# Score tiles of a fused attention block as single 512-column products, the far-side term masked per query block

## The chip, the cores and the metric

The kernel runs on one core of a Trainium2 chip. The metric is the device time of one execution in microseconds; the median of several executions counts.

## The reference

A transformer block over 16 sequences of 1024 tokens with 256 channels: adaptive layer norm, attention with 16 heads of 16 channels, a residual, and a feed-forward over the better half of the tokens. The change is in the attention scores:

```
Q = (x @ Wq.T).reshape(B, S, H, dk)
K = (x @ Wk.T).reshape(B, S, H, dk)
V = (x @ Wv.T).reshape(B, S, H, dk)
pos = jnp.arange(S)
rel_idx = jnp.clip(pos[None, :] - pos[:, None], -MAX_REL, MAX_REL) + MAX_REL   # MAX_REL = 32
rel_k = rel_k_emb[rel_idx]
rel_v = rel_v_emb[rel_idx]
scores = jnp.einsum('bihd,bjhd->bhij', Q, K) * inv_sqrt_dk
scores = scores + jnp.einsum('bihd,ijd->bhij', Q, rel_k) * inv_sqrt_dk
attn = jax.nn.softmax(scores, axis=-1)
ctx = jnp.einsum('bhij,bjhd->bihd', attn, V)
ctx = ctx + jnp.einsum('bhij,ijd->bihd', attn, rel_v)
```

The relative term is constant for keys more than 32 positions ahead of the query and for keys more than 32 behind. The kernel adds the "behind" constant to every key (it sits in the key projection) and keeps, per query, the scalar c = Q · (rel_k[last] − rel_k[first]), the far-side term, for the keys ahead. Positions near the diagonal are corrected from a table.

## The kernel before

The program has a set-up, a projection stage over the 16 sequences (`project`), a small set-up of the attention (`setup_attend`), the attention over 64 groups of 4 heads (`attend`, one group is a **step**), and the feed-forward. Each engine has its own program; they meet at semaphores. Nothing schedules them but the order in which the code is written.

**Projection.** Q and K come out of `project` as three bf16 parts each (`part1` to `part3`), whose products give close to f32 precision, and go to DRAM (`q_parts`, `k_parts`). The scalars c of 16 heads are split the same way into slot 4 of the parts and stored to rows 2 to 4 of `c_parts` (L323); rows 0 and 1 of `c_parts` are zeros, written once from the tile `zero` (L140), which GpSimd clears at the start (L153).

**Operand tiles.** `qpk` (4 buffers) and `kpk` (3 buffers) hold in partitions 0 to 95 (ROWS = 96) the paired parts of Q and K. Partitions 96 and 97 of `qpk` take the negated row maximum in two parts (M_ROWS = 98) and partitions 98 to 100 the three parts of c (C_ROWS = 101); in `kpk` these partitions are all ones, set once by GpSimd (L686). So a product over 96 rows is the plain score, one over 98 rows has the maximum subtracted, and one over 101 rows has c added as well. For a step, SyncE loads 6 pieces of `qpk` (L768), the rows from `c_parts` (L769), the values `vraw` (L779) and 6 pieces of `kpk` (L774). These loads are for the step four (Q) or three (K) ahead.

**Score tiles.** A step makes 64 pairs of tiles of 128x512, four heads by 16 tiles, with one counter `t` from 0 to 63. `score_cols(t)` makes scores of the step's own group with keys on partitions and queries in columns (product at L917); VectorE adds the near-diagonal table on the tiles that touch the diagonal (L1155), ScalarE exponentiates (L1083), and `values` multiplies by the values (L928), once in four `t`. `score_rows(t)` makes the next group's scores with queries on partitions (L903), adds near-diagonal corrections as one 128x128 and up to two 128x32 products with the identity `identb`, and VectorE takes the row maximum (`tmax`, L1118). TensorE waits before the product of `score_rows(t)` until VectorE has read the tile two before (`s_free`), and before that of `score_cols(t)` until ScalarE has read the tile three before (`exp_ok`).

Since c belongs only to keys ahead of the query, a tile that the diagonal cuts is made in pieces with different numbers of rows: in `score_rows` up to two, in `score_cols` up to three, since a piece there also ends where pairs of query blocks do (`pieces`, `whole_pairs`). Every second step also makes tables for two later groups, eight small products at a time (L876).

**The chain of a group's end.** Three tiles into a step the context of the group before goes to `ctxs`; SyncE moves its row sums to `rs` (L820), and at t = 10 VectorE inverts them (`invert`, L1137), whether they have landed or it must wait.

## Time and profile before

| | |
|---|---|
| median of 3 runs | 6568.28 us (6564.5 to 6569.17) |
| profiled execution, its own time | 6581.05 us |
| span in the profile | 6579.3 us |
| granted TensorE clock, mean | 0.949 |
| attention steps, about | 790 to 5720 us |
| step with tables / without | about 80 us / about 73 us |

The profiled execution's time is its span and 1.75 us around it. A row of a timeline gives the start of an instruction or of a run of like instructions, in steps of 10 ns. TensorE starts a product before the one before it has left the array, so what a product costs is the distance between starts, not its duration.

### The profile page before, as it was taken

What the parts mean: (1) busy time and instruction counts of PE and PEld (TensorE: products, weight loads), DVE (VectorE), ACT (ScalarE), POOL (GpSimd) and SP (SyncE); (2) the same over time, 40 slices, a digit from 0 to 9 for tenths busy, and PEclk for the clock granted to TensorE, in tenths of its full rate; (3) what the DMA queues carried; (4) which work ended last, traced back from release to release, by engine and by line L of the source; (5) the groups of instructions that cost most, each with busy time, mean ns of one, the idle gap of its engine ahead of it and who ended that gap; (6) DMA issues with size and microseconds to landing.
All of it is one profiled execution on the core that took longest, in us unless ns stands there. A gap on an engine that the chain in (4) does not pass through costs nothing. (4 is left out here: it accounts for less than half of the span.)

```text
span 6579.3 us, 164066 instructions
## 1 busy us (share of the span) xinstructions
PE 5981.0 (91%) x67980; PEld 3204.0 (49%) x67980; DVE 4328.4 (66%) x9393; ACT 3313.1 (50%) x5811; POOL 1251.9 (19%) x1295
## 2 busy tenths in 40 slices
PE   5777599999999999999999999999999999679887
PEld 2344255555455454454555554555555455345554
DVE  4555466666666676666766666666676666378885
ACT  2344165565555555555565555555555555422222
POOL 2333111111111111111111111111111111124343
PEclk7889599999999999999999999999999999889998
DMA  3344322222222222222222122222222221124443
GB/s 100 135 148 143 65 33 36 35 35 39 43 35 38 35 36 35 35 37 44 40 35 36 35 35 35 35 46 36 38 37 35 35 38 29 46 101 128 141 128 102
DMA packets 283094, 377.79 MB, mean 57 GB/s; under 512 B 131103, under 2 KB 218369, under 8 KB 269573
## 3 DMA queue, kind: packets, MB, share of 16 engines
q1 hardware_dynamic: 270084, 342.40, 24.1%
q0 software_dynamic: 12288, 25.21, 1.6%
q8 instruction: 521, 8.54, 0.6%
q14 instruction: 201, 1.64, 0.1%
HBM read 244.04 MB, written 129.62 MB: 57 GB/s over the span
## 5 line engine op out<-in xcount | busy, mean ns | idle before, releaser
L1118 DVE TENSOR_REDUCE tmax<-pp 128x1 f32<-128x512 f32 x4096 | 2770.7, 685 | 718.8 <-PE pp L903 657.6
L1083 ACT ACTIVATE prob<-pp 128x512 f32<-128x512 f32 x4096 | 2382.2, 598 | 1222.9 <-DVE pp L1155 774.7
L917 PE MATMUL pp<-qpk,kpk 98*128 98x512 bf16 (+5 forms) x6656 | 1653.7, 311 | 39.4 <-PEq L992 16.5
L903 PE MATMUL pp<-kpk,qpk 96*128 96x512 bf16 (+7 forms) x5632 | 1609.9, 330 | 43.1 <-DVE tmax L1118 20.9
L1155 DVE TENSOR_TENSOR pp<-pp,dt 128x160 f32<-128x160 f32 (+2 forms) x2560 | 797.3, 312 | 711.1 <-PE pp L917 695.7
L1195 POOL COPY dt<-prob 128x768 f32<-128x768 f32 (+2 forms) x640 | 433.1, 677 | 4190.6 <-PE pp L928 4190.6
L928 PE MATMUL pp<-prob,vs 128*17 128x512 f32 (+3 forms) x11264 | 1086.0, 486 | 7.6 <-PEq L1013 6.1
L917 PEld LDWEIGHTS pp<-qpk,kpk 98*128 98x128 bf16 (+1 forms) x6656 | 558.9, 100 | 830.5 <-ACT prob L1083 518.9
L903 PE MATMUL pp<-identb,dt 128*32 128x32 bf16 (+1 forms) x5632 | 806.4, 203 | 0.0
L903 PEld LDWEIGHTS pp<-kpk,qpk 96*128 96x128 bf16 (+1 forms) x5632 | 531.4, 100 | 495.1 <-DVE tmax L1118 324.4
L903 PEld LDWEIGHTS pp<-identb,dt 128*32 128x32 bf16 (+1 forms) x5632 | 447.9, 96 | 657.3 <-issue 545.1
L943 PE MATMUL pp<-dt,rvt 128*16 128x32 f32 x16384 | 526.7, 244 | 51.8 <-issue 51.6
L943 PEld LDWEIGHTS pp<-dt,rvt 128*16 128x16 f32 x16384 | 493.8, 107 | 114.3 <-issue 114.0
L876 PE MATMUL pp<-qpk,rkp 96*128 96x64 bf16 x6144 | 478.1, 234 | 56.1 <-PEq L866 40.7
L946 PE MATMUL pp<-dt,rvt 128*16 128x28 f32 x4096 | 513.0, 244 | 15.7 <-issue 15.5
L948 PE MATMUL pp<-dt,rvt 128*16 128x28 f32 x4096 | 509.3, 242 | 4.5 <-issue 4.4
L1048 ACT ACTIVATE dt<-pp 128x512 f32<-128x512 f32 (+1 forms) x768 | 443.2, 577 | 103.9 <-PE pp L876 95.2
L876 PEld LDWEIGHTS pp<-qpk,rkp 96*128 96x128 bf16 x6144 | 367.9, 111 | 129.9 <-issue 41.0
L1101 ACT ACTIVATE ctxs<-pp 128x512 f32<-128x512 f32 x128 | 77.8, 608 | 685.8 <-PE pp L948 685.8
L948 PEld LDWEIGHTS pp<-dt,rvt 128*16 128x16 f32 x4096 | 370.7, 118 | 11.6 <-issue 11.3
L946 PEld LDWEIGHTS pp<-dt,rvt 128*16 128x16 f32 x4096 | 354.8, 115 | 13.8 <-issue 13.7
L928 PEld LDWEIGHTS pp<-prob,vs 128*17 128x17 f32 x11264 | 266.4, 116 | 172.4 <-issue 150.7
(143 smaller groups left out, 4794.2 us busy)
## 6 DMA issues: line engine op xcount, KB each, us to landing
qpk<-q_parts SPq DMA_DIRECT2D x384, 128.0 KB
kpk<-k_parts SPq DMA_DIRECT2D x384, 128.0 KB, 7.3
xin<-in_L_attn_x_dram SPq DMA_DIRECT2D x32, 1024.0 KB, 5.8
rb<-recip_by_head SPq DMA_DIRECT2D x256, 128.0 KB, 2.7
q_parts<-part SPq DMA_DIRECT2D x96, 256.0 KB, 2.2
k_parts<-part SPq DMA_DIRECT2D x96, 256.0 KB, 2.3
v_by_block<-vout SPq DMA_DIRECT2D x128, 128.0 KB, 1.7
rb<-v_by_block SPq DMA_DIRECT2D x64, 256.0 KB, 7.2
```

Of the source, the lines that this page charges most:

```text
L876: mm = pe.matmul(out[:, k], w["rkp"][0:ROWS, at:at + P], q[:, a], start=True, stop=True)
L903: mm = pe.matmul(o, l, r, start=(n == 0), stop=(n == len(mms) - 1), skip_group_check=True)
L917: mm = pe.matmul(to, kpk[0:rows, b3, at:at + P], queries(qpk[0:rows, b4], h, lo, hi), start=(n == 0), stop=True, skip_group_check=True)
L928: mm = pe.matmul(ctxT[32 * h:32 * h + DK + 1, lo:hi], vs[:, b2, jb, :, far * HB + h], prob[:, q % RING * HB + h, lo - c * CH:hi - c * CH], ...
L943: pe.matmul(out[32 * q:32 * q + DK], w["rvt"][:, XW - 1 - x], win[:, :, :, x], start=True, stop=(0 < q < 3), skip_group_check=True)
L946: pe.matmul(out[0:DK, :, 1:NB], w["rvt"][:, XW - 1 - x], win[:, :, 0:NB - 1, x], start=False, stop=True, skip_group_check=True)
L948: mm = pe.matmul(out[96:96 + DK, :, 0:NB - 1], w["rvt"][:, XW - 1 - a], win[:, :, 1:NB, a], start=False, stop=True, skip_group_check=True)
L1048: act.activation(to[:, :, j0:j1, x0:x0 + XF], src[:, :, i0:i0 + j1 - j0, :], ACT.Copy).then_inc(dt_ok, 1)
L1083: act.activation(prob[:, q % RING * HB + t % HB], bank(ST_BANKS[t % 3]), ACT.Exp, scale=SCALE).then_inc(exp_ok, 1)
L1118: v.tensor_reduce(tmax[:, t // NC, t % NC:t % NC + 1], bank(S_BANKS[t % 2]), AX, ALU.max).then_inc(s_free, 1)
L1155: v.tensor_tensor(cols, cols, dt[:, i % Q_BUFS, h, jb, x0:x0 + hi - lo], ALU.add).then_inc(added, 1)
L1195: pool.tensor_copy(dt[:, b4, :, jb, x0:x0 + hi - lo], prob[:, s0:s0 + HB, lo - c * CH:hi - c * CH]).then_inc(pool_step, 1)
```

## The change

Every score tile becomes one product of 512 columns. On the query side the three parts of c are stored in 12 rows: row `n*4 + j` holds part n, but only in the columns of query block j of each half (BLOCKS = 4 blocks of 128 in a half of 512), zero elsewhere. On the key side two groups of 12 rows say where they count: group M_ROWS to D_ROWS (98 to 109) has for block j ones at the keys of blocks after j, group D_ROWS to C_ROWS (110 to 121) has ones at blocks up to j. `rows_for` picks: 110 rows where query and key half are the same (only keys ahead get c), 122 where all keys lie ahead (the two groups add up to ones everywhere), 98 where none does.

In `project` the scalars' parts go to a new tile `cmask` of 16 partitions by 24576 bf16, cleared once by GpSimd, and three stores per sequence carry four rows each. In `setup_attend` GpSimd sets ones in one buffer of `kpk` in place of three, seven DMAs clear parts of it from the zeros in `c_parts`, and two DMAs copy it to the other buffers. A step loads 14 and 12 rows of `c_parts` in two DMAs in place of 5 rows in one.

```diff
@@ constants
+BLOCKS = 4
+CM = 3 * BLOCKS
 M_ROWS = ROWS + 2
-C_ROWS = ROWS + 5
+D_ROWS = M_ROWS + CM
+C_ROWS = D_ROWS + CM
@@ setup_project
-            sp.wait_ge(zero_ok, 2)
+            sp.wait_ge(zero_ok, 3)
...
             pool.memset(zero[:], 0.0).then_inc(zero_ok, 1)
+            pool.memset(w["cmask"][:], 0.0).then_inc(zero_ok, 1)
@@ project
-                for n, part in enumerate((part1, part2, part3)):
-                    sp.dma_start(dr["c"][2 + n, bass.ds(b * H, H)], part[0:H, p, 4]).then_inc(parts_out[p], 16)
+                for n in range(3):
+                    rows = dr["c"][2 + n * BLOCKS:2 + (n + 1) * BLOCKS, bass.ds(b * H, H)]
+                    sp.dma_start(rows.rearrange("j r s -> r j s"), w["cmask"][:, p, n]).then_inc(parts_out[p], 16)
@@ setup_attend
+            sp.wait_ge(pool_step, 1)
+            cleared = 0
+            for base, spans in ((M_ROWS, [(j, 0, j + 1) for j in range(BLOCKS)]),
+                                (D_ROWS, [(j, j + 1, BLOCKS) for j in range(BLOCKS - 1)])):
+                for j, lo, hi in spans:
+                    rows = w["kpk"][base + j:base + CM:BLOCKS, 0].rearrange("r (n t) -> r n t", t=BLOCKS * P)
+                    none = bass.AP(dr["c"].tensor, 0, [[0, CM // BLOCKS], [0, HB * NC], [1, (hi - lo) * P]])
+                    sp.dma_start(rows[:, :, lo * P:hi * P], none).then_inc(marked, 16)
+                    cleared += 16
+            sp.wait_ge(marked, cleared)
+            for b in range(1, K_BUFS):
+                sp.dma_start(w["kpk"][ROWS:C_ROWS, b], w["kpk"][ROWS:C_ROWS, 0]).then_inc(marked, 16)
             sp.wait_ge(split, 1)
...
             sp.wait_ge(packed, 16 * len(K_PARTS))
+            sp.wait_ge(marked, cleared + 16 * (K_BUFS - 1))
...
-            for b in range(K_BUFS):
-                pool.memset(w["kpk"][ROWS:C_ROWS, b], 1.0).then_inc(pool_step, 1)
+            pool.memset(w["kpk"][ROWS:C_ROWS, 0], 1.0).then_inc(pool_step, 1)
@@ attend, load_q
-            sp.dma_start(qpk[ROWS:C_ROWS, b4], dr["c"][:, bass.ds(g * HB, HB)].rearrange("r h t -> r (h t)")).then_inc(q_in[b4], 16)
+            for at, n in ((ROWS, 0), (D_ROWS, 2)):
+                sp.dma_start(qpk[at:at + 2 + CM - n, b4],
+                             dr["c"][n:, bass.ds(g * HB, HB)].rearrange("r h t -> r (h t)")).then_inc(q_in[b4], 16)
@@ attend, score_rows
-                for j in range(2):
-                    lo, hi = (c * CH, min((c + 1) * CH, (ib + 1) * P)) if j == 0 else (max(c * CH, (ib + 1) * P), (c + 1) * CH)
-                    rows = (ROWS, C_ROWS)[j]
-                    if lo < hi:
-                        mms.append((out[:, lo - c * CH:hi - c * CH], queries(qpk[0:rows, b4], h, ib * P, ib * P + P),
-                                    kpk[0:rows, b3, h * S + lo:h * S + hi]))
+                rows = rows_for(ib // BLOCKS, c)
+                mms.append((out, block_of(qpk[0:rows, b4], h, ib), kpk[0:rows, b3, h * S + c * CH:h * S + (c + 1) * CH]))
@@ attend, score_cols
-                parts = [(far, *part) for far, lo, hi in pieces(jb, c) for part in whole_pairs(lo, hi)]
-                for n, (far, lo, hi) in enumerate(parts):
-                    rows = C_ROWS if far else M_ROWS
...
+                rows = rows_for(c, jb // BLOCKS)
+                mm = pe.matmul(out.rearrange("p (n o a) -> p n o a", a=P, o=2), kpk[0:rows, b3, at:at + P],
+                               by_pairs(qpk[0:rows, b4, h * S + c * CH:h * S + (c + 1) * CH]), start=True, stop=True)
```

On TensorE, the place is the first step's tiles from t = 8 to t = 10, the first whose key block lies past the first block; `pp<-qpk,kpk` is `score_cols`, `pp<-kpk,qpk` is `score_rows`. Before:

```order
L917 MATMUL pp<-qpk,kpk 128x128 x2
L917 MATMUL pp<-qpk,kpk 128x256
L903 MATMUL pp<-kpk,qpk 128x512
L903 MATMUL pp<-identb,dt 32x32
L917 MATMUL pp<-qpk,kpk 128x128 x2
L917 MATMUL pp<-qpk,kpk 128x256
L903 MATMUL pp<-kpk,qpk 128x128
L903 MATMUL pp<-kpk,qpk 128x384
L903 MATMUL pp<-identb,dt 128x128
L903 MATMUL pp<-identb,dt 32x32
```

The same place in the changed kernel:

```order
L922 MATMUL pp<-qpk,kpk 128x512
L913 MATMUL pp<-kpk,qpk 128x512
L913 MATMUL pp<-identb,dt 32x32
L922 MATMUL pp<-qpk,kpk 128x512
L913 MATMUL pp<-kpk,qpk 128x512
L913 MATMUL pp<-identb,dt 128x128
L913 MATMUL pp<-identb,dt 32x32
```

Three pieces of a `score_cols` tile and two of a `score_rows` tile have become one each; the products with the identity stand where they stood.

On SyncE's queue, the place is one step's loads. Before:

```order
L768 DMA qpk<-q_parts 16x4096 x4
L769 ISA
L769 DMA qpk<-c_parts 5x4096
L779 ISA
L779 DMA rb<-v_by_block 128x8x64
```

In the changed kernel:

```order
L780 DMA qpk<-q_parts 16x4096 x4
L782 ISA
L782 DMA qpk<-c_parts 14x4096
L782 ISA
L782 DMA qpk<-c_parts 12x4096
```

One DMA of 5 rows has become two with 26 rows together, ahead of the same loads of values and keys.

## Rows read from the trace of the kernel before

**Rows 1.** The page: busy time by engine, share of the span, instructions
```profile
PE 5981.0 (91%) x67980; PEld 3204.0 (49%) x67980; DVE 4328.4 (66%) x9393; ACT 3313.1 (50%) x5811; POOL 1251.9 (19%) x1295
...
PEclk7889599999999999999999999999999999889998
```

**Rows 2.** Busy time by window: attention steps, and the loads before them
```profile
3000.00:4000.00 1000.00, 967.82 (x12989) 508.44 (x12987) 673.70 (x1386) 576.29 (x1021) 145.33 (x167) 0.98 0.23 37
...
700.00:708.00 8.00, 0.00 (x0) 0.00 (x0) 0.00 (x0) 0.00 (x0) 0.00 (x0) 0.50 1.06 140
```

**Rows 3.** The page's groups of instructions: the two score products and their weight loads
```profile
L917 PE MATMUL pp<-qpk,kpk 98*128 98x512 bf16 (+5 forms) x6656 | 1653.7, 311 | 39.4 <-PEq L992 16.5
L903 PE MATMUL pp<-kpk,qpk 96*128 96x512 bf16 (+7 forms) x5632 | 1609.9, 330 | 43.1 <-DVE tmax L1118 20.9
...
L903 PEld LDWEIGHTS pp<-kpk,qpk 96*128 96x128 bf16 (+1 forms) x5632 | 531.4, 100 | 495.1 <-DVE tmax L1118 324.4
```

**Rows 4.** TensorE's timeline (start us, us, engine, line, operation), start of the stretch
```profile
1000.05 0.41 PE L917 MATMUL pp<-qpk,kpk 101*128 101x256 bf16 x2
1000.30 0.38 PE L903 MATMUL pp<-kpk,qpk 96*128 96x512 bf16 x1
1000.52 0.34 PE L903 MATMUL pp<-identb,dt 128*128 128x128 bf16 x2
...
1001.92 0.39 PE L903 MATMUL pp<-kpk,qpk 96*128 96x128 bf16 x2
1002.15 0.34 PE L903 MATMUL pp<-identb,dt 128*128 128x128 bf16 x2
```

**Rows 5.** The same timeline, end of the stretch
```profile
5393.98 0.40 PE L917 MATMUL pp<-qpk,kpk 98*128 98x512 bf16 x1
5394.22 0.38 PE L903 MATMUL pp<-kpk,qpk 101*128 101x512 bf16 x1
5394.44 0.39 PE L917 MATMUL pp<-qpk,kpk 98*128 98x512 bf16 x1
5394.84 0.39 PE L903 MATMUL pp<-kpk,qpk 96*128 96x512 bf16 x1
...
5398.32 0.41 PE L917 MATMUL pp<-qpk,kpk 101*128 101x128 bf16 x3
5398.56 0.38 PE L903 MATMUL pp<-kpk,qpk 96*128 96x512 bf16 x1
```

**Rows 6.** Who waited for whom: us in total, times, longest
```profile
PEld pp L903 <- DVE tmax L1118: 324.4, 740, 0.8
...
DVE rs L1137 <- DVEq L1136: 27.6, 3, 26.9
```

**Rows 7.** Timeline of the first set-up, GpSimd, VectorE and SyncE's queue
```profile
1.51 6.91 POOL L153 MEMSET zero<- 64x8192 bf16 x1
...
17.31 2.03 DVE L203 COPY wqT<-pt 128x64 f32<-128x64 f32 x8 [2.78 <-PE pt L169]
...
29.93 0.18 DVE L215 TENSOR_SCALAR cth<-cth 128x32 f32<-128x32 f32 x1
...
47.05 0.38 SPq L142 DMA_DIRECT2D mod_row<-modr  x1
```

**Rows 8.** Timeline of the attention's set-up
```profile
674.03 10.41 POOL L686 MEMSET kpk<- 5x4096 bf16 x3 [9.39 <-POOLq L239]
...
682.50 1.99 DVE L702 TENSOR_SCALAR tab<-rkT 16x65 f32<-16x65 f32 x1
...
687.20 3.79 SPq L680 DMA_DIRECT2D rkp<-tabp  x6
```

**Rows 9.** First product of the attention, and SyncE and VectorE in one step
```profile
708.14 0.62 PE L876 MATMUL pp<-qpk,rkp 96*128 96x64 bf16 x8 [40.66 <-PEq L866]
...
3053.37 0.61 SPq L820 DMA_DIRECT2D rs<-ctxs  x1
...
3058.66 0.34 DVE L1137 RECIPROCAL rs<-rs 128x32 f32<-128x32 f32 x1
```

**Rows 10.** The page's DMA issues: KB each, median us to landing
```profile
v_by_block<-vout SPq DMA_DIRECT2D x128, 128.0 KB, 1.7
```

More of the change, by code:

```diff
@@ L71, in scratch @@
         k=t("k_parts", [3, B * NG * DK, HB * S], BF16),
-        c=t("c_parts", [5, B * NG * HB, S], BF16),
+        c=t("c_parts", [2 + CM, B * NG * HB, S], BF16),
         v=t("v_by_block", [NB, P, B * NG * DK * HB]),
@@ L254, in project @@
         hT = sb("hT", [P, 2, KT, S])
-        part1 = sb("part1", [P, 2, 5, S], BF16)
-        part2 = sb("part2", [P, 2, 5, S], BF16)
-        part3 = sb("part3", [P, 2, 5, S], BF16)
+        part1 = sb("part1", [P, 2, 4, S], BF16)
+        part2 = sb("part2", [P, 2, 4, S], BF16)
+        part3 = sb("part3", [P, 2, 4, S], BF16)
         RESTS = 4
@@ L284, in project, with columns @@
         STORES = 3 * (QK // 2) + 3
-        def columns(part, f, p):
-            rows, col = (P if f < QK else H), f % NC * CH
-            cols = part[0:rows, p, f // 2, col:col + CH]
-            return cols if QK // 2 <= f < QK else by_pairs(cols)
+        def columns(n, f, p):
+            col = f % NC * CH
+            if f < QK:
+                cols = (part1, part2, part3)[n][:, p, f // 2, col:col + CH]
+                return cols if f >= QK // 2 else by_pairs(cols)
+            rows = w["cmask"][:, p, n]
+            return bass.AP(rows.tensor, rows.offset + col, [rows.ap[0], [2 * S + PAIR, 2], [S + 1, 2], [2, P]])
         def as_columns(ap, f):
@@ L385, in step @@
                         v.wait_ge(rest_free, f - RESTS + 1)
-                    first = columns(part1, f, p)
+                    first = columns(0, f, p)
                     if QK // 2 <= f < QK:
@@ L431, in step @@
                     pool.wait_ge(part2_ok, f + 1)
-                    pool.tensor_tensor(columns(part3, f, p), as_columns(rest[0:rows, f % RESTS], f), columns(part2, f, p),
+                    pool.tensor_tensor(columns(2, f, p), as_columns(rest[0:rows, f % RESTS], f), columns(1, f, p),
                                        ALU.subtract).then_inc(pool_step, 1)
@@ L463, in split @@
                 act.wait_ge(qkc_full, f + 1)
-                out, src = columns(part1, f, p), as_columns(bank(f)[0:rows, :], f)
+                out, src = columns(0, f, p), as_columns(bank(f)[0:rows, :], f)
                 if QK // 2 <= f < QK:
@@ L473, in split_again @@
                 act.sem_inc(ps_free, 1)
-                act.activation(columns(part2, f, p), as_columns(rest[0:rows, f % RESTS], f), ACT.Copy
+                act.activation(columns(1, f, p), as_columns(rest[0:rows, f % RESTS], f), ACT.Copy
                                ).then_inc(part2_ok, 1)
@@ L607, in pieces, with rows_for, block_of @@
     return found
-def whole_pairs(lo, hi):
-    cuts = [lo, hi]
-    for cut in (-(-lo // PAIR) * PAIR, hi // PAIR * PAIR):
-        if lo < cut < hi:
-            cuts.append(cut)
-    cuts = sorted(set(cuts))
-    return list(zip(cuts, cuts[1:]))
-def queries(ap, h, lo, hi):
-    at = h * S + lo // PAIR * PAIR
-    if hi - lo == P:
-        o = lo // P % 2
-        return ap[:, at + o:at + PAIR:2]
-    return by_pairs(ap[:, at:at + hi - lo])
+def rows_for(query_half, key_half):
+    if query_half == key_half:
+        return D_ROWS
+    return C_ROWS if query_half < key_half else M_ROWS
+def block_of(ap, h, jb):
+    at = h * S + jb // 2 * PAIR
+    return ap[:, at + jb % 2:at + PAIR:2]
 NEAR = [(jb, c) for jb in range(NB) for c in range(NC) if window(jb, c)]
@@ L910, in score_cols @@
                 at = h * S + jb * P
-                parts = [(far, *part) for far, lo, hi in pieces(jb, c) for part in whole_pairs(lo, hi)]
-                for n, (far, lo, hi) in enumerate(parts):
-                    rows = C_ROWS if far else M_ROWS
-                    to = out[:, lo - c * CH:hi - c * CH]
-                    if hi - lo > P:
-                        to = to.rearrange("p (n o a) -> p n o a", a=P, o=2)
-                    mm = pe.matmul(to, kpk[0:rows, b3, at:at + P], queries(qpk[0:rows, b4], h, lo, hi),
-                                   start=(n == 0), stop=True, skip_group_check=True)
+                rows = rows_for(c, jb // BLOCKS)
+                mm = pe.matmul(out.rearrange("p (n o a) -> p n o a", a=P, o=2), kpk[0:rows, b3, at:at + P],
+                               by_pairs(qpk[0:rows, b4, h * S + c * CH:h * S + (c + 1) * CH]), start=True, stop=True)
                 mm.then_inc(st_win if WIN[t // HB] else st_plain, 1)
```

9 lines of the change are left out of this document (5 added, 4 removed).

## The prediction

> **What bounds the kernel now.** I read the busy times first. TensorE is busy 91% of the span, VectorE 66%, ScalarE 50% [rows 1]. The change acts in the attention steps, so the next view is a window inside them: in 1000 us TensorE is busy 968 us, VectorE 674, ScalarE 576, at a granted clock of 0.98, that is nearly always at the 2.4 GHz level [rows 2]. So the steps go at TensorE's pace, and what shortens TensorE's stream there shortens the kernel, unless another engine is waited for at that very place.
>
> The third view, the groups of instructions, tempts to a wrong sum. The products at L917 and L903 together are busy 3263 us, and each has a weight load of 100 ns [rows 3]. But a product's duration overlaps the next one. The view that decides is TensorE's timeline, where the cost of a tile is the distance from its first product's start to the start of what comes next.
>
> **Counts.** A step has 64 tiles of each kind. L917 has 6656 products, 104 a step, and L903 has 5632 of them, 88 a step [rows 3]. After the change each has 64. Removed are 40 + 24 = 64 products and weight loads per step, 4096 in all, of 67980 [rows 1]. The number of columns streamed stays the same; no product with the identity, no table and no value product changes.
>
> **What a removed product is worth.** I took the tiles between 1000 and 5400 us, 57 steps, and averaged the distance from a tile's first score product to the next instruction of another kind, over the tiles without a wait and at full clock (within 25 ns above the lower quartile of their form). The first and last such tiles are in [rows 4, 5].
> - `score_cols`, to the following L903: one product of 512 columns takes 239 ns (2280 tiles; 5393.98 to 5394.22 in [rows 5]). Three products of 128, 128, 256 take 244.3 ns (456 tiles; 5398.32 to 5398.56), three in the order 256, 128, 128 take 245.7 (456), two of 256 take 246.1 (453; 1000.05 to 1000.30 in [rows 4]). Each form occurs 8 times a step: 8 x (5.2 + 6.6 + 7.0) = 150 ns a step.
> - `score_rows`, to the product with the identity that follows: 128 + 384 columns take 223.4 ns (456 tiles; 1001.92 to 1002.15 in [rows 4]), 256 + 256 take 229.9, 384 + 128 take 223.8. One product of 512 ahead of the identity takes 224.0 (1000.30 to 1000.52), but 218.1 ahead of L917 (5394.22 to 5394.44 in [rows 5]). It is not shown how much of the 6 ns between these two belongs to the change from 96 rows to 128; a tile of 110 rows could lose it. Against 224.0 the gain is 8 x (-0.6 + 5.9 - 0.2) = 41 ns a step, against 218.1 it is 182. I take the middle, 112.
>
> Together 262 ns a step, 4 ns for each removed product. Both ends: 191 and 332 ns. Over 64 steps that is 16.8 us, from 12.2 to 21.2. An outer bound is the 10 ns in which the rows are given: 4096 x 10 ns = 41 us.
>
> The Trainium skill, "TensorE: Matmul & The Clock Gate", section "Wait — 56ns, not 53.3ns?", puts a fixed cost of about 2.5 ns on each matmul at the full clock whatever its size. By it the 4096 products are worth 10 us, as an estimate; the rows above give more for `score_cols`, 3.8 ns each, and leave both values open for `score_rows`.
>
> **More rows.** The products go from 96, 98 and 101 rows to 98, 110 and 122. In [rows 4, 5] a tile of 96 rows and one of 101 rows keep the same distance, 0.22 us (1000.30 and 5394.22), and their weight loads take 100 ns alike. I cost it at nothing.
>
> **What is swallowed.** TensorE's weight load at L903 waited for VectorE's maximum of the tile two before 740 times, 11.6 a step [rows 6]; an example is the start at 5394.84, 0.40 us after the L917 at 5394.44 [rows 5], where 0.24 is the free distance. At such a place time that TensorE saved in the two tiles before only lengthens the wait. Two tiles hold 2/64 of 262 ns, 8 ns; 11.6 such places swallow 95 ns of 262. That leaves 167 ns a step, **10.7 us**.
>
> **The first set-up.** GpSimd clears 24576 more elements a partition. By the row of `zero`, 8192 elements in 6.91 us [rows 7], that is 20.7 us, from 8.4 to 29.1. SyncE waits for it with the store of `c_parts`' zeros, and behind that store stands L142, which waits for VectorE until 47.05 anyway [rows 7]: nothing, with 18 us of cover. VectorE runs beside it. Whether GpSimd can hold VectorE up is seen at L702: 65 elements took 1.99 us and ended as GpSimd's memset at L686 did (684.44), while L215, the same operation on 32 elements, took 0.18 [rows 7, 8]. Here the copies at L203 read PSUM, take 0.25 us for 64 elements, and no memset stood beside them in this trace. The first of the kind of L702 is L215 at 29.93, after the memset's end [rows 7, 8]. I take nothing; if all VectorE work had to wait, it would be 29.1 - 17.3 = 11.8 us.
>
> The Trainium skill, "SBUF — State Buffer", says that GpSimd and a two-port operation of VectorE exclude each other for a whole instruction. L702's 1.99 us agree with it.
>
> **The projection.** The three stores per sequence carry 128 KB in place of 32; they are waited for two sequences later. Element counts on the engines stay. Nothing.
>
> **The attention's set-up.** GpSimd's memset is one of 3.5 us in place of three, so L702 is not held: 1.99 - 0.2 = 1.8 us less before L680 [rows 8]. SyncE issues seven clearing DMAs from 677.5 on, waits for them and issues two copies; at L680's 0.63 us an issue (3.79 for 6) and the 1.7 us to land of a 128 KB store [rows 8, 10] that ends near 677.5 + 4.4 + 1.7 + 1.3 = 684.9, just before VectorE releases L680 at about 685.4. The copies can land behind L680's own 3.8 us of issues. Gain 1.8 us; if they land late, a loss of up to 3.
>
> **The first loads.** Before the first product at 708.14 SyncE has two loads of Q outstanding [rows 9], and the DMA engines are full, 140 GB/s at a share of 1.06 [rows 2]. Each now carries 26 rows of 8 KB in place of 5, together 344 KB more: **+2.5 us**.
>
> **The loads in a step.** 172 KB more is 1.2 us on the engines. Q is wanted more than a step later, so they themselves are hidden. But `rs` (L820) is issued while they run, and VectorE wants it at t = 10, 5.3 us later (3053.37 to 3058.66 [rows 9]). VectorE waited there measurably only 3 times [rows 6]. I take a few late ones, 0.5 us in all.
>
> **Sum.** -10.7 - 1.8 + 2.5 + 0.5 = -9.5 us, about -10. The profiled execution took 6581.05 (span 6579.3 and 1.75), so its like would take 6571; the median of the runs shown lies 12.8 us lower, 6568.28, and I predict **6558 us** for it, -0.15%.
>
> A measurement of this kernel tells about 0.2%, 13.1 us, from no change. My forecast lies inside that, close to its edge.
>
> **Rivals.**
> - **Faster, below 6555.2.** The waits at L903 shift instead of swallowing, and whole tiles keep 218 ns ahead of the identity: the 21.2 us pass whole, less 1.2 us of set-ups and loads (-1.8 + 2.5 + 0.5), -20, 6548. For it: TensorE's 97% busy share [rows 2]. Against it: 740 waits. Chance 0.37.
> - **No gain.** The 64 tiles' pace is set by VectorE's and ScalarE's chain oftener than the waits tell, or the 11.8 us of the first set-up are real: -10 + 11.8, 6570. It is the case in which the change doesn't do what it says. VectorE at 67% busy speaks against the first, the absence of such a pair in the trace leaves the second open. Chance 0.10.
> - **Slower, above 6581.4.** One mechanism: `rs` lands after t = 10. The loads end 1.2 us later, L820's packets stand behind them, VectorE stalls at L1137, and the tiles of TensorE with it. At the full 1.2 us in each of 64 steps this costs 77 us, 6635; it decides from (13.1 + 10) / 64 = 0.36 us a step on; at 0.5 us a step it gives 6590. For it: only 5.3 us lie between issue and use. Against it: 3 waits in the whole trace. Chance 0.13.
> - **The forecast**, a gain of 4 to 13 us. Chance 0.40.
>
> **Range.** The forecast's own range is 6555 to 6564. Taking in the faster case to nearly twice the full saving (6538) and the no-gain case with room for run to run differences up to 6580, I leave out about 2 in 10. Chances: faster 0.37, same 0.40 + 0.10 = 0.50, slower 0.13.
>
> **What would show it.** In the changed kernel L922 and L913 have 4096 products each; an L922 of 512 columns stands 0.24 us ahead of L913, an L913 tile 0.22 ahead of L922. If these distances were above 0.25 at 110 or 122 rows, more rows cost something, and I am wrong at that step. A step with tables shortens by about 0.25 us, one without by less. L702 takes 0.2 us, the first product of the attention starts within 2 us of 708. VectorE's waits at the reciprocal stay few; if they sum to over 10 us, the slower rival is at work. If VectorE's copies at the start of the program stretch to about 29 us, GpSimd holds them.

## The result: 0.25% slower, where 0.15% faster was forecast

The changed kernel took 6584.19 us (median of 10 runs, 6578.31 to 6590.92) against 6568.0 us for the kernel before on the same chip (10 runs, 6562.01 to 6578.1). The ratio is 1.0025, with a 95% interval of 1.0017 to 1.0034: 16 us more. The forecast was 6558 us, range 6538 to 6580. One execution of the kernel before in a later run (e12) took 9855 us and is left out of its ratio.

The page of the changed kernel, its busy times, answers [rows 1]:

```profile
PE 5939.4 (90%) x63884; PEld 2890.8 (44%) x63884; DVE 4327.0 (66%) x9393; ACT 3309.7 (50%) x5811; POOL 1265.6 (19%) x1294
```

4096 products are gone, and TensorE is busy 42 us less. So the edit did to the instructions what it says. The groups of the two score products, for [rows 3]:

```profile
L922 PE MATMUL pp<-qpk,kpk 110*128 110x512 bf16 (+2 forms) x4096 | 1635.0, 400 | 36.0 <-PEq L997 20.3
L913 PE MATMUL pp<-kpk,qpk 110*128 110x512 bf16 (+2 forms) x4096 | 1588.0, 388 | 47.1 <-DVE tmax L1123 24.8
...
L913 PEld LDWEIGHTS pp<-kpk,qpk 110*128 110x128 bf16 (+2 forms) x4096 | 415.8, 102 | 490.6 <-DVE tmax L1123 436.4
```

The attention did get shorter. Each step turns its row maxima with a small product, `turn_max`; the window from the first to the last of them holds 63 steps. First in the kernel before, then in the changed one (columns as in [rows 2]):

```profile
792.60:5644.60 4852.00, 4707.83 (x62679) 2456.47 (x62680) 3296.62 (x6803) 2805.99 (x4962) 709.83 (x816) 0.98 0.22 36
```

```profile
830.10:5647.20 4817.10, 4672.63 (x58646) 2151.25 (x58646) 3296.73 (x6803) 2804.62 (x4962) 709.79 (x816) 0.99 0.23 38
```

It takes 35 us less, but it begins 37.5 us later. The profiled execution of the kernel before took 13 us more than the median and that of the changed kernel 0.1, so the 35 us are likely more than the medians would show. The loss therefore lies before the attention. The last V copy of the projection starts at 670.0 us before and 706.2 after: 36 us for 16 sequences. One sequence shows where. VectorE's timeline (start, duration, then in brackets the idle time before it and who ended it), before and after:

```profile
299.52 1.08 DVE L402 COPY vout<-ps 128x512 f32<-128x512 f32 x1 [4.04 <-DVEq L399]
300.98 1.06 DVE L402 COPY vout<-ps 128x512 f32<-128x512 f32 x1 [0.38 <-DVEq L399]
303.49 1.07 DVE L402 COPY vout<-ps 128x512 f32<-128x512 f32 x1 [1.45 <-DVEq L399]
304.94 1.07 DVE L402 COPY vout<-ps 128x512 f32<-128x512 f32 x1 [0.38 <-DVEq L399]
...
313.67 2.71 DVE L355 BATCH_NORM_STATS2 stats<-xin 128x6 f32<-128x256 f32 x8 [0.69 <-DVEq L353]
```

```profile
308.91 1.07 DVE L410 COPY vout<-ps 128x512 f32<-128x512 f32 x1 [4.06 <-DVEq L407]
310.36 1.07 DVE L410 COPY vout<-ps 128x512 f32<-128x512 f32 x1 [0.38 <-DVEq L407]
315.46 1.07 DVE L410 COPY vout<-ps 128x512 f32<-128x512 f32 x1 [4.03 <-DVEq L407]
316.91 1.07 DVE L410 COPY vout<-ps 128x512 f32<-128x512 f32 x1 [0.38 <-DVEq L407]
...
325.61 2.71 DVE L363 BATCH_NORM_STATS2 stats<-xin 128x6 f32<-128x256 f32 x8 [0.67 <-DVEq L361]
```

There are four V copies a sequence and two V buffers. The third copy writes into the buffer that the first filled, and waits until both stores of that buffer have landed. That wait, 1.45 us before, is 4.03 us now. SyncE's queue shows what stands ahead of those stores:

```profile
299.50 1.34 SPq L323 DMA_DIRECT2D c_parts<-part  x3
301.08 6.08 SPq L328 DMA_DIRECT2D v_by_block<-vout  x8
307.90 0.41 SPq L297 DMA_DIRECT2D xin<-in_L_attn_x_dram  x1
```

```profile
308.88 1.40 SPq L331 DMA_DIRECT2D c_parts<-cmask  x3
310.52 8.61 SPq L336 DMA_DIRECT2D v_by_block<-vout  x8
319.87 0.41 SPq L304 DMA_DIRECT2D xin<-in_L_attn_x_dram  x1
```

The three c stores of 128 KB are issued just ahead of the V stores. For the first V stores of this sequence, two answers of the trace, three stores before and then two after: issues with their durations in ns (min/median/max), and the time from issue to landing in us.

```profile
L328 SPq DMA_DIRECT2D v_by_block<-vout x3: 332/350/351, 301.1 to 302.4; - x3
...
DMA to landing us min/median/max: 1.7/1.7/1.8
```

```profile
L336 SPq DMA_DIRECT2D v_by_block<-vout x2: 1071/1107/1143, 310.5 to 311.8; - x2
...
DMA to landing us min/median/max: 3.6/3.8/4.1
```

They take 3.6 to 4.1 us to land instead of 1.7, and each holds SyncE 1.1 us instead of 0.35. The page's medians over all DMAs, for [rows 10], hide most of this, because two of eight V stores are hit hard and the others little:

```profile
v_by_block<-vout SPq DMA_DIRECT2D x128, 128.0 KB, 2.3
...
c_parts<-cmask SPq DMA_DIRECT2D x48, 128.0 KB, 3.7
```

### The profile page after: what moved, and what is told of

It reads as the page before. It is cut to its first block and busy times, and to the rows that moved or that the text cites. A ratio compares the mean times of both kernels' runs of the same rounds, so it can differ in the third digit from the quotient of the medians.

```text
span 6582.6 us, 156043 instructions
## 1 busy us (share of the span) xinstructions
PE 5939.4 (90%) x63884; PEld 2890.8 (44%) x63884; DVE 4327.0 (66%) x9393; ACT 3309.7 (50%) x5811; POOL 1265.6 (19%) x1294
## 5 line engine op out<-in xcount | busy, mean ns | idle before, releaser
L922 PE MATMUL pp<-qpk,kpk 110*128 110x512 bf16 (+2 forms) x4096 | 1635.0, 400 | 36.0 <-PEq L997 20.3
L913 PE MATMUL pp<-kpk,qpk 110*128 110x512 bf16 (+2 forms) x4096 | 1588.0, 388 | 47.1 <-DVE tmax L1123 24.8
L913 PEld LDWEIGHTS pp<-identb,dt 128*32 128x32 bf16 (+1 forms) x5632 | 445.2, 95 | 948.8 <-issue 781.9
L913 PE MATMUL pp<-identb,dt 128*32 128x32 bf16 (+1 forms) x5632 | 804.5, 202 | 3.6 <-issue 3.6
L922 PEld LDWEIGHTS pp<-qpk,kpk 110*128 110x128 bf16 (+2 forms) x4096 | 407.2, 100 | 803.4 <-ACT prob L1088 511.0
L913 PEld LDWEIGHTS pp<-kpk,qpk 110*128 110x128 bf16 (+2 forms) x4096 | 415.8, 102 | 490.6 <-DVE tmax L1123 436.4
```

The source lines that it names most:

```text
L913: mm = pe.matmul(o, l, r, start=(n == 0), stop=(n == len(mms) - 1), skip_group_check=True)
L922: mm = pe.matmul(out.rearrange("p (n o a) -> p n o a", a=P, o=2), kpk[0:rows, b3, at:at + P], by_pairs(qpk[0:rows, b4, h * S + c * CH:h * ...
```

## The experiments

Each is compared with the kernel before on its own chip. The period of the projection splits into three parts that can be read in VectorE's timeline: from the first V copy to the fourth, from there to the first `bn_stats` of the next norm, and from there to the next V copy. Some names are needed: ScalarE rounds a product to bf16 (`part`), VectorE subtracts that from the product (`rest`), so that the next part can be made from what remains; the norm is VectorE's work on the next sequence's x, and the **turns** are TensorE's transposes of the result. Here are means over eight sequences of each profile, with the start of the last V copy and the ratio:

| kernel | V copies | to bn_stats | to next V copy | period | last V copy | ratio [95%] |
|---|---|---|---|---|---|---|
| before | 5.5 | 8.3 | 23.8 | 37.6 | 670.0 | 1 |
| changed | 8.0 | 8.4 | 23.8 | 40.2 | 706.2 | 1.0025 [1.0017, 1.0034] |
| e1 stores only | 8.0 | 8.4 | 23.8 | 40.2 | 705.7 | 1.0065 [1.0051, 1.0079] |
| e2 attention only | 5.5 | 8.5 | 23.8 | 37.7 | 669.7 | 0.9968 [0.9957, 0.9978] |
| e3 V stores first | 5.3 | 12.8 | 23.8 | 41.9 | 727.9 | 1.0075 [1.0061, 1.0088] |
| e4 4 V buffers | 4.3 | 9.3 | 23.8 | 37.4 | 663.6 | 0.9965 [0.9951, 0.9978] |
| e7 before, 4 V buffers | 4.3 | 8.3 | 23.8 | 36.5 | 650.3 | 0.9973 [0.9964, 0.9983] |
| e8 as e4, early hand-over | 4.3 | 9.3 | 23.8 | 37.4 | 664.6 | 0.9964 [0.9951, 0.9977] |
| e9 x ahead | 8.0 | 7.7 | 23.8 | 39.5 | 697.2 | 1.0014 [1.0005, 1.0023] |
| e10 before, x ahead | 5.5 | 7.7 | 23.8 | 37.0 | 655.6 | 0.9992 [0.9983, 1.0] |
| e11 x ahead, 4 V buffers | 4.3 | 8.4 | 23.8 | 36.6 | 649.9 | 0.9944 [0.9931, 0.9957] |
| e13 spread | 6.5 | 8.5 | 23.9 | 38.9 | 685.4 | 0.9999 [0.999, 1.0008] |
| e14 before, wide stores spread | 6.5 | 8.2 | 23.8 | 38.5 | 680.9 | 1.0035 [1.0021, 1.0048] |
| e15 spread, 4 V buffers, x ahead | 4.3 | 7.7 | 23.8 | 35.9 | 641.1 | 0.9934 [0.992, 0.9948] |

The third column is the same in all within 0.1 us. Single last V copies are less exact than periods: in a second profile of the kernel before (e12) the period is 37.6 again, but the last V copy starts at 665.3, 4.7 us earlier. The loss of the change is the first column, 2.5 us a sequence.

**e1: the stores alone.** The kernel before, with each c store widened to the changed kernel's 128 KB.

```diff
-                    sp.dma_start(dr["c"][2 + n, bass.ds(b * H, H)], part[0:H, p, 4])
+                    rows = dr["c"][2 + n * BLOCKS:2 + (n + 1) * BLOCKS, bass.ds(b * H, H)]
+                    sp.dma_start(rows.rearrange("j r s -> r j s"), part[0:H, p, 4:5].broadcast_to([H, BLOCKS, S]))
```

> The kernel before, with the three stores of the far-side scalars per sequence widened from 32 to 128 KB, as in the changed kernel (each row stored four times; the attention reads five of the fourteen rows). Theory Q (queue): the stores of V stand behind the wider stores, land later, and VectorE waits for its two V buffers; the projection's period goes from 37.7 to about 40.1 us, +36 us in the projection, the whole 0.45 to 0.6% slower than the kernel before, attention steps as before. Rival M (masking tile): it is the new tile's write patterns on ScalarE, VectorE and GpSimd that cost the time; then this kernel stays within 0.1% of the kernel before.

The attention reads five of the fourteen stored rows, so its far-side term isn't the right one; the counts and sizes are those of the kernel before.

Measured: 6617.18 us, 43 us more by the ratio (34 to 52), a little more than expected. The period is that of the changed kernel to 0.1 us, and the last V copy is 0.5 us from it. The projection's loss comes from the stores, with nothing of the attention changed.

**e2: the attention alone.** The changed kernel's attention and its set-up, with the projection, the 32 KB stores and the first set-up of the kernel before. The 14 and 12 rows that a step loads on the query side are copies of one row of zeros, so the far-side term is left out of the scores.

```diff
-                             dr["c"][n:, bass.ds(g * HB, HB)].rearrange("r h t -> r (h t)"))
+                row = dr["c"][0:1, bass.ds(g * HB, HB)].rearrange("r h t -> r (h t)")
+                sp.dma_start(qpk[at:at + 2 + CM - n, b4], row.broadcast_to([2 + CM - n, HB * S]))
```

> The changed attention (single 512-column products, 98/110/122 rows, 26 rows loaded) with the projection of the kernel before; the 26 rows of the far-side term are read from a row of zeros, so that term is left out. Theory S (steady): the tiles save what their starts show, about 8 us, and starts of steps at the low clock come and go by chance; 0.1 to 0.2% faster than the kernel before. Theory W (whole): the 35 us by which the attention was shorter in the two profiles are the change's; 0.5% faster. The measured +16 us and the 36 us lost in the projection leave room for about 20: 0.3% faster.

Measured: 6557.22 us, 0.32% or 21 us less (14 to 28). That is what was expected. The two halves sum to +22 us, the change measures +16: they are the whole of it within the intervals.

**e3: the V stores ahead of the c stores** (the changed kernel, the two blocks of SyncE's program exchanged).

> The changed kernel with one move: SyncE issues the eight stores of V before the three of the far-side scalars. Theory Q: the stores of V land in 1.7 us again, the projection's period returns to 37.7 us or a little below (the kernel before had 1.05 us of the same wait); 36 to 45 us less than the changed kernel, so 0.3 to 0.4% below the kernel before. Rival B (bytes): the 0.3 MB more per sequence slow every transfer, the share of the DMA engines went from 0.41 to 0.46; then the period stays at 39.5 to 40 us.

```profile
320.51 6.08 SPq L331 DMA_DIRECT2D v_by_block<-vout  x8
326.85 1.40 SPq L337 DMA_DIRECT2D c_parts<-cmask  x3
328.99 0.58 SPq L304 DMA_DIRECT2D xin<-in_L_attn_x_dram  x1
```

```profile
337.10 2.70 DVE L363 BATCH_NORM_STATS2 stats<-xin 128x6 f32<-128x256 f32 x8 [1.97 <-DVEq L361]
```

Measured: 6624.58 us, slower still, where 0.3 to 0.4% faster than the kernel before was expected. The V copies lost their wait (5.3 us, the kernel before's 5.5), so what stands ahead of the V stores is what delayed them. But the second column grew by 4.4 us. The c stores now stand ahead of the load of x and of `mcol`, SyncE's last issues in a sequence: these end 6.7 us after the fourth V copy in place of 3.8, and x lands 12.7 us after it in place of 8.2 (means over the eight sequences). The load of x is issued at 328.99 and its norm begins 8.1 us later, against 5.7 in the changed kernel (319.87 to 325.61). So the c stores' work moved from one wait to another, and the second one costs more. What VectorE waits for there, besides x, is told under e8.

**e4: four V buffers** (the changed kernel, `vout` and its semaphores 4 in place of 2), **and e7**, the same edit in the kernel before.

```diff
-        vout = sb("vout", [P, 2, 2, NG, DK, HB])
+        vout = sb("vout", [P, 4, 2, NG, DK, HB])
...
-                    v.wait_ge(v_out[f % 2], 32)
+                    v.wait_ge(v_out[f % 4], 32)
```

> The changed kernel with four V buffers in place of two, stores in the same order as in the changed kernel. Theory Q: VectorE waits for no V buffer any more, the wait of some 3.9 us at the third copy goes, and the period falls to 36.5 to 37.7 us, as with the stores of V first or better. Rival B: the stores of V land late as before, but the period stays near 40 us because x, Q and K are late too.

```profile
296.93 1.08 DVE L410 COPY vout<-ps 128x512 f32<-128x512 f32 x1 [3.54 <-DVEq L407]
298.39 1.09 DVE L410 COPY vout<-ps 128x512 f32<-128x512 f32 x1 [0.38 <-DVEq L407]
299.86 1.06 DVE L410 COPY vout<-ps 128x512 f32<-128x512 f32 x1 [0.38 <-PE ps L543]
301.30 1.06 DVE L410 COPY vout<-ps 128x512 f32<-128x512 f32 x1 [0.38 <-DVEq L407]
```

Measured: 6551.48 us, 0.9965, with the period in the expected range. The copies run 1.46 us apart, and the kernel is 0.6% faster than the changed one. The store itself is as slow as it was (3.5 to 4.1 us); nobody waits for it.

> The kernel before with four V buffers in place of two. Its third V copy waited 1.05 us a sequence. If the V buffers are in the projection's cycle, the period falls from 37.7 to about 36.9 us, 10 to 13 us less, 0.15 to 0.2% faster. If something else sets the cycle there (SyncE's queue, x), it stays at 37.7: no change.

Measured: 6547.82 us, 0.9973, 18 us less where 10 to 13 were expected. The kernel before also had 1.1 us of this wait. Between e7 and e4 the period still differs by 0.9 us, in the second column: with wide c stores SyncE is through with its V stores and loads 0.7 us later after the fourth copy (4.5 us in place of 3.8).

**e8: as e4, and the part buffers handed over before the V stores.**

> The changed kernel with four V buffers, and SyncE hands the next sequence's part buffers to ScalarE right after the far-side stores, ahead of the eight stores of V and the load of x, in place of behind them. If SyncE's in-order queue is in the cycle, as the run with the stores of V first suggests (its period rose to 41.8 us with the far-side stores at the end), the period falls from 37.3 by the time of the V stores and the x load that ScalarE no longer waits for, up to 5 us a sequence: 33 to 36 us, 0.6 to 1% faster than the kernel before. Rival: TensorE's and VectorE's own work sets the period of 37.3; then no change against four V buffers alone (0.35% faster than before).

Here SyncE hands the part buffers to ScalarE ahead of the V stores; in the other kernels it does so behind its last issue, the load of `mcol`. In the kernel before, the place looks like this:

```profile
308.49 0.44 SPq L298 DMA_DIRECT2D mcol<-mod_col  x1
309.31 1.33 ACT L468 ACTIVATE part<-ps 128x512 bf16<-128x512 f32 x2 [6.95 <-ACTq L479]
310.08 1.29 DVE L391 TENSOR_TENSOR rest<-ps,part 128x512 f32<-128x512 f32 x2 [4.08 <-ACT part L468]
```

And in e8, where the fourth V copy starts at 301.96 and the issue of `mcol` at 306.22:

```profile
305.78 0.69 DVE L404 TENSOR_TENSOR rest<-ps,part 128x512 f32<-128x512 f32 x1 [2.75 <-ACT part L481]
...
311.31 2.71 DVE L368 BATCH_NORM_STATS2 stats<-xin 128x6 f32<-128x256 f32 x8 [1.12 <-DVEq L366]
```

Measured: 0.9964, every column as in e4, so the expected 0.6 to 1% didn't come. But the hand-over is waited for. In all sixteen other profiles ScalarE's first `part` of a sequence starts 0.37 to 0.38 us after the issue of `mcol` ends (means over eight sequences), and VectorE's first `rest` waits for it: 3.9 us in the kernel before, 4.6 in e4, 6.8 in e3. In e8 that wait falls to 1.9 us, and what was gained is waited for at the norm, which stands idle 2.0 us in place of e4's 0.7 until x has landed.

**e9, e10, e11: x one sequence further ahead.** By then I held that the period is a cycle through SyncE's queue, with the load of x in it.

```diff
-                    load(sp, b + 1, 1 - p)
+                    load(sp, b + 2, p)
```

> The changed kernel with SyncE's load of x issued one sequence further ahead: the load of sequence b + 2 stands where the load of b + 1 stood, so no x load stands behind the stores of the sequence that the norm waits for. The three c stores stay at 128 KB, and there are 2 V buffers. Theory Q (the period of the projection is a cycle through SyncE's queue: V copies, V stores, x load, bn_stats, turns, V products): the wait of the turns (8.46 us of each 40.1 in the changed kernel) goes, the period falls from 40.1 to 31 to 34 us, and the whole kernel to 6450 to 6500 us. Rival W (the wait of the V copies for free V buffers sets the period, the late x load only follows it): the period stays at 37 us or above, and the time at 6530 us or above. The attention is the changed kernel's (mean step 76.4 to 76.6 us).

> The kernel before with the same load of x one sequence further ahead, c stores of 32 KB. Theory Q: once no x load stands behind the stores, their width costs little: the period is within 1 us of that of the changed kernel with x ahead (31 to 34 us), against 37.7 now, and the time 6460 to 6510 us. Rival W: the period stays 36 us or above, and 2 us or more below the changed kernel with x ahead, since the V copies still wait for landed stores. If both periods fall but stay 2 us or more apart, both mechanisms are at work: the cycle through the x load, and the V copies that wait behind wide c stores.

> The changed kernel with the load of x one sequence further ahead and with 4 V buffers in place of 2, so both candidates for the wait are taken away. Theory Q: the period is 30 to 33 us, near TensorE's busy time of 29 us in one period, and at most 2 us below the kernel with x ahead alone; the time 6440 to 6490 us, the fastest of all. Rival W: the period stays near the 37.3 us of 4 V buffers alone, and the time near 6540 us: then the engines' own hand-overs set it.

Measured: 1.0014, 0.9992, 0.9944. Theory Q's forecasts fell, and rival W's came true. Without any wait for x the period of e9 is 39.5 us, not 31 to 34. The load of x is 0.7 us of the period in either kernel, and 0.9 with four V buffers (9.3 to 8.4). The row of the turns' wait, 8.46 us, had misled me: TensorE waits there for VectorE's norm, and the norm stands on VectorE behind the V copies and the first `rest` operations of the next sequence. The V copies' wait for landed stores, rival W, stands. SyncE's queue isn't out of the cycle by that, since VectorE needs two things from it before the norm: x, and the hand-over of the part buffers ahead of the first `rest`. e9 to e11 moved x and left the hand-over (the first `rest` waits 3.9 us in e9 as before), e8 moved the hand-over and left x. No run moved both, so how far the period would fall then isn't shown; e8's 2.0 us of waiting for x are an estimate of what it would gain over e4.

**e12: the kernel before once more.**

> The kernel before once more, unchanged, for two measures of chance: its ratio to itself should be 1.000 within 0.001. If the first 16 steps of attention reach the full clock earlier in the changed kernel by what its tiles are, this profile has again 23 or more of 64 steps that start at the low granted clock, and a mean step of 76.9 us or more; if that differs between executions of one kernel whatever the tiles are, it may have 14 to 20 and a mean step of 76.4 to 76.7 us.

Measured: ratio 1.0002 [0.9993, 1.001]; 23 steps have a stretch at the low granted clock in their first 25 us, and the mean step is 77.05 us. These are the values expected if the tiles decide. It is used under the attention, below.

**e13, e14, e15: the same bytes from other partitions.** What was open is why three stores of 128 KB hold the queue so long. In the changed kernel the 192 packets of 2 KB of a sequence's c stores take 306 ns each and last from 0.8 to 5.4 us after the first V copy; the 1 KB packets of the V stores take 46 ns. The stretch of the c stores, in windows, first in the changed kernel, then in e13 (the last three columns are the granted clock, the DMA engines' busy share and GB/s):

```profile
309.70:312.70 3.00, 1.47 (x9) 1.07 (x7) 1.35 (x2) 0.78 (x1) 0.00 (x0) 1.00 0.94 104
```

```profile
305.10:307.40 2.30, 0.77 (x6) 0.46 (x4) 1.06 (x1) 0.78 (x1) 0.00 (x0) 1.00 0.72 193
```

The 16 DMA engines are 94% busy and move 104 GB/s. The c stores read partitions 0 to 15, one for each head; the V stores read 128. In e13 the far-side term is made on every eighth partition, in e14 the stores of e1 read every eighth partition of another tile, and e15 adds e11's two edits to e13.

```diff
-                    sp.dma_start(rows.rearrange("j r s -> r j s"), w["cmask"][:, p, n])
+                    sp.dma_start(rows.rearrange("j r s -> r j s"), w["cmask"][0:P:P // H, p, n])
```

> The changed kernel with the far-side term held by every eighth SBUF partition (0, 8, ... 120) in place of partitions 0 to 15; the same 128 KB go out in each c store, with the same packets of 2 KB, and the product that makes the term has 128 output rows, 112 of them of zeros. In the changed kernel the packets of the c stores take about 300 ns each and about 100 KB land in a microsecond, while the 1 KB packets of the V stores, read from 128 partitions, take 47 ns and 250 to 330 KB land in one. Theory S (reading from 16 neighbouring partitions is what makes the c stores slow, and the V stores that are issued behind them wait for it): the packets get faster by a third or more, c stores land in 3 us or less (3.7 now), the first V stores in 3 us or less (3.6 to 4.1 now), the V copies take 6.8 us or less in place of 8.0, the period is 39 us or less and the kernel 0.998 of the kernel before, give or take 0.002. The Trainium skill, SBUF - State Buffer, section on the DMA port swizzle, has partitions 0 to 15 reach 4 of 16 ports, and every eighth partition 8 of them; by it the rate doubles. Rival P (packets of 2 KB, or the bytes alone, set the pace): packets still take 280 ns or more, the period stays at 40 us and the ratio at 1.002 to 1.004.

```profile
303.85 2.11 SPq L332 DMA_DIRECT2D c_parts<-cmask  x3
306.20 6.31 SPq L337 DMA_DIRECT2D v_by_block<-vout  x8
```

```profile
303.87 1.08 DVE L411 COPY vout<-ps 128x512 f32<-128x512 f32 x1 [4.03 <-DVEq L408]
305.33 1.06 DVE L411 COPY vout<-ps 128x512 f32<-128x512 f32 x1 [0.38 <-DVEq L408]
308.84 1.07 DVE L411 COPY vout<-ps 128x512 f32<-128x512 f32 x1 [2.45 <-DVEq L408]
```

Measured: 6565.18 us, ratio 0.9999: the whole kernel is as fast as the kernel before. The projection still has a period 1.3 us longer (38.9 against 37.6), which the attention makes up. The same number of packets of the same size take 123 ns each, 0.40 of the time, and the c stores are done after 2.3 us in place of 4.6. They land in 2.4 us, the first V stores in 1.8 to 2.0, and the third copy waits 2.45 us.

> The kernel of e1 (the kernel before with c stores widened to 128 KB) with one difference: the stores read 16 partitions that lie 8 apart, of the part of the first queries, in place of partitions 0 to 15 of the far-side part; the far-side term in the scores is therefore other data. e1 had a period of 40.1 us and a ratio of 1.0065. Theory S: period 39 us or less, ratio 1.001 to 1.004. Rival P: period 40.1 us and ratio 1.005 to 1.008, as in e1.

Measured: 1.0035 against e1's 1.0065, period 38.5 against 40.2, packets 123 ns against 297. It differs from e1 in the partitions read, and in the data that they hold, and in nothing else on this path (its far-side term, too, isn't the right one), so theory S stands and rival P falls. The Trainium skill, "SBUF — State Buffer", section "Door 1: The DMA port swizzle (why `[64,N]` ≈ `[32,N]`)", says that DMA bandwidth depends on how many of 16 ports the partitions reach. By its map, partitions 0 to 15 reach 4 ports, a quarter of its 436 GB/s, which is 109 GB/s as an estimate, and every eighth partition reaches 8, for which the same estimate gives 218 GB/s. The windows' 104 and 193 GB/s lie near these, at 0.95 and 0.89; of the 193, 22 belong to the V stores.

> The changed kernel with the three edits together: far-side term on every eighth partition, 4 V buffers, and the load of x one sequence further ahead. With 4 V buffers the V copies don't wait for stores, so the spread is worth little on top: the period is 36.4 us, as with the other two edits alone (36.6), and the time within 0.1% of theirs (0.9944 of the kernel before). If the period falls below 36 us, the DMA engines held something else that the theory doesn't name.

Measured: 6523.19 us, ratio 0.9934, the fastest of all and 0.9% faster than the changed kernel. The period is 35.9 us, under the 36.4 expected and under the 36 that was to mean something else is at work. It is the second column (8.4 in e11, 7.7 here): SyncE's last issue ends 3.8 us after the fourth copy in place of 4.5, and the hand-over and the first `rest` come 0.7 us earlier with it.

**e5 and e6: one kind of tile back in pieces** in the changed kernel, `score_cols` in e5 and `score_rows` in e6, with the products cut as in the kernel before, at 98 and 122 rows.

> The changed kernel with the score_cols tiles in pieces again (2560 products more, 98 and 122 rows), score_rows tiles whole. The two profiles of the old attention have steps of 77.02 us and 23 to 26 starts of steps at the low clock, the four of the new one 76.5 and 14 to 19. Steady theory: the pieces cost what their starts showed, 150 ns a step at most, so 3 to 10 us over the changed kernel, and the low-clock starts have nothing to do with pieces. Clock theory: pieces of a step's first tiles bring the low-clock starts back; 20 or more of them, steps near 77.0 us, 20 to 30 us over the changed kernel.

> The changed kernel with the score_rows tiles in pieces again (1536 products more), score_cols tiles whole. Steady theory: 41 to 182 ns a step, 2 to 10 us over the changed kernel, low-clock starts stay at 14 to 19. Clock theory: as for the other half, part of the 20 to 30 us comes back here, and the two halves together make up the difference.

Measured: 1.0056 [1.0043, 1.0069] and 1.0044 [1.003, 1.0059], against 1.0025 of the changed kernel: about 0.3% and 0.2%, 20 and 12 us. Either cut alone gives back part of the attention's gain. The profiles show less of it: mean steps of 76.58 and 76.50 us, where the changed kernel has 76.46, so 7.5 and 2.6 us over 63 steps, which is what the steady theory forecast. The clock theory asked for steps near 77.0 us in e5; that fell. The time at the low clock within the attention is 102 us in e5 and 77 in e6.

## Why the prediction was wrong, step by step

**The projection: this step failed.** It read: "The three stores per sequence carry 128 KB in place of 32; they are waited for two sequences later. Element counts on the engines stay. Nothing." It is true that nobody waits soon for the c stores themselves. The step left out who stands behind them on the same queue. The V stores do, and VectorE waits for those in the same sequence. [Rows 10] had the V store's 1.7 us, and the wait of the third copy, 1.45 us, could be seen in the trace, so each us of delay there had to come out whole. Measured: 2.5 us in each of 15 periods, 37.5 us; 36.2 by the last V copy, shown by e1 from the one side and by e2, e4 and e13 from the other. With +36 in place of 0 the sum would have been +27 us, slower. That the kernel measured only +16 is due to a second error, the other way, in the next step.

**What a removed product is worth: right in the steady steps, the whole three times too small.** For the tiles that can be compared between 1000 and 5400 us, one L922 of 512 columns ahead of L913 takes 238.7 to 239.2 ns at 98, 110 and 122 rows (239 foretold), and an L913 of 122 rows ahead of L922 218.1 ns (218 foretold). Ahead of the identity a tile of 110 rows takes 220.1 ns, between my two bounds, 218.1 and 224.0. Two such distances:

```profile
5397.62 0.40 PE L922 MATMUL pp<-qpk,kpk 98*128 98x512 bf16 x1
5397.86 0.38 PE L913 MATMUL pp<-kpk,qpk 122*128 122x512 bf16 x1
```

From the seventeenth tile of a step on, the median distances between tiles sum to 176 ns less than before in a step with tables and to 72 less in one without. That is some 120 ns a step, 8 us in all; I had 167 and 10.7. Whole steps without any stretch at the low clock agree: on the mean they are 0.13 us shorter in the nine profiles with single products than in the six with the old ones (the two groups of the next paragraph), 8 us as well. By the Trainium skill's fixed cost of 2.5 ns a product ("TensorE: Matmul & The Clock Gate", "Wait — 56ns, not 53.3ns?") it would be 10 us, as an estimate; the measured 120 ns for 64 products are 1.9 ns each. TensorE's weight loads waited for the maximum 961 times in place of 740 [rows 6], so the swallowing is there, and greater than I took it.

But the attention is not 10.7 us shorter. Nine profiles with single products have a mean step of 76.49 us (76.35 to 76.61), six with the old products 76.94 (76.78 to 77.05): 0.45 us a step, **29 us**; e2's ratio says 14 to 28. What is not in the steady part lies in the first 16 tiles of steps, where the trace shows TensorE at 1.2 GHz for a stretch. The time at that clock within the attention is 69 to 103 us in the nine, 113 to 164 us in the six. e12 was to tell whether this is chance: it has 135 us, and the two groups don't overlap in 15 profiles. (Counted by steps with such a stretch in their first 25 us they do: 22 in e11, 20 in e7.) So the changed attention goes with less time at the low clock. What makes it so is open. It isn't shown to be the single products: e5 has 40 of the 64 removed products of a step back and e6 the other 24, and with 102 and 77 us both stay in the range of the nine. Either it takes the pieces of both kinds, or it is something else of the change, as its rows or its loads in a step. Nor is the size settled: within a group 1 us less at the low clock goes with only 0.2 to 0.4 us less time, which for the 50 us between the groups' means makes 10 to 20 us of the 29. [Rows 2] gave me a granted clock of 0.98 "nearly always", and I priced the rest at nothing.

With +36 us in the projection and 29 in place of 10.7 in the attention the sum is +8 us, against +16 (11 to 22) measured.

**More rows: right.** The distances from L922 to L913 above are the same at all three heights within 0.5 ns.

**The first set-up: right.** The memset took 20.57 us (20.7 foretold), and the zeros were stored at 29.00, 18 us ahead of the store that waits anyway. VectorE's copies were not slowed, 2.03 us for 8 as in [rows 7].

```profile
8.36 20.57 POOL L157 MEMSET cmask<- 16x24576 bf16 x1
...
16.68 2.03 DVE L207 COPY wqT<-pt 128x64 f32<-128x64 f32 x8 [2.78 <-PE pt L173]
...
29.00 0.53 SPq L143 DMA_DIRECT2D c_parts<-zero  x1
```

**The attention's set-up and first loads: right in sum.** The operation that GpSimd held up for 1.99 us takes 0.24. From the last V copy to the first product of the attention it is 39.4 us (706.2 to 745.6) after 38.1 (670.0 to 708.14), +1.3 where -1.8 + 2.5 = +0.7 was foretold.

```profile
710.21 3.51 POOL L698 MEMSET kpk<- 26x4096 bf16 x1 [12.18 <-POOLq L243]
...
718.47 0.24 DVE L714 TENSOR_SCALAR tab<-rkT 16x65 f32<-16x65 f32 x1
...
745.62 0.62 PE L890 MATMUL pp<-qpk,rkp 96*128 96x64 bf16 x8 [46.42 <-PEq L880]
```

**`rs`, the slower rival's place: not at work.** VectorE waited at the reciprocal 32.0 us in all, 11 times, where it was 27.6 and 3 times [rows 6]; 4 us, not 77.

**The rivals.** The faster one (the full 21 us pass) comes nearer to the attention's gain, though not for its reason: the distances gave 8 us, not 21. The slower side came true through a mechanism that I had not listed: a wait of VectorE, but in the projection. Of the signs I named, "the first product of the attention starts within 2 us of 708" was the one that would have found it: it starts at 745.6.

## What to carry to other kernels

A DMA that nobody waits for still costs what stands behind it on its queue: list the transfers issued after it, ask which engine waits for those and how soon, and count a store's time by the partitions it reads as well as by its bytes. Look at the waits of a stage with few buffers before making any transfer in it wider; here a second pair of V buffers was worth 0.6% in the changed kernel and 0.27% in the kernel before, nearly as much as the change won in 64 steps of attention (0.32%). And look for everything that a waiting engine needs from a queue: the 8.5 us ahead of the turns seemed to lead to the load of x, and taking that load out of the way gave 0.7 us, because the hand-over of the part buffers comes nearly as late from the same queue.

## What the runs showed of the hardware

- Packets of 2 KB read from partitions 0 to 15 took 306 ns with 12 in place of 3 to each partition in flight (130 ns in the kernel before, with 48 of them), and 123 ns when read from every eighth partition. 384 KB took 4.6 and 2.3 us.
- An issue on SyncE took 1.07 to 1.14 us in place of 0.33 while the c stores' packets were under way, and its store landed in 3.6 to 4.1 us in place of 1.7. In e13, with the packets faster, the issues of the c stores themselves took 0.56 us.
- TensorE's time at the low clock within one and the same attention differed between profiles of like kernels by 34 us and more, with an effect of some 10 us on a single profiled time. A difference of 0.1% between two single profiles of such a kernel tells nothing.
